# Graph attention's queries, edge scores and three projections as pairs of f16 parts, with scales from column lengths

## What was changed

The turned x, the three weight matrices, the queries, the even part of the scores, the scores and the turned sums are each kept as two f16 parts (a value and what its rounding leaves), where they were float32 or three bf16 parts. A projection adds three of the four products of parts. Each weight matrix is scaled by the length of its longest column, which is found once ahead of the first projection, and the scales are taken out again at later operations. The rest of x and of the turned sums is computed by VectorE from PSUM after ScalarE's copy, and TensorE waits for it. The count of edges per pair of nodes moves behind the first projections.

```diff
@@ -1506,31 +1506,35 @@
...
-        at_node = sb("at_node", [P, 2, EC, N], BF16)
-        pairs = sb("pairs", [P, EC, N * N], BF16)
-        gather = sb("gather", [P, EDGES], BF16)
+        at_node = sb("at_node", [P, 2, EC, N], F16)
+        pairs = sb("pairs", [P, EC, N * N], F16)
+        gather = sb("gather", [P, EDGES], F16)
+        all_ones = sb("l2_all_ones", [P, P])
+        lengths, limits, scales = (sb(f"l2_{k}", [P, n]) for k, n in (("lengths", 4), ("limits", 4), ("scales", 5)))
+        gain = sb("l2_gain", [P, 2])
+        w_halves = sb("l2_w_halves", [P, 2, 2, 3 * D + HEADS], F16)
...
-        xt = sb("l2_xt", [P, 2, P])
-        xqs, xq_rest = [sb(f"l2_xq{s}", [P, 3, D], BF16) for s in range(2)], sb("l2_xq_rest", [P, D])
+        xt = sb("l2_xt", [P, 2, 2, P], F16)
+        xqs = [sb(f"l2_xq{s}", [P, 2, D], F16) for s in range(2)]
...
-        score, rest = (leaky[j][:, :].rearrange("p (e r) -> p e r", e=EC) for j in range(2))
+        score = leaky[0][:, :].rearrange("p (e r) -> p e r", e=EC)
         by_row = leaky[2][:, :]
-        part = [sb(f"part{j}", [P, EC, P], BF16) for j in range(3)]
+        part = [sb(f"part{j}", [P, EC, P], F16) for j in range(2)]
...
+        products = ((0, 0), (0, 1), (1, 0))
+        X_SCALE = HALVES_TOP / D ** 0.5
...
-                mm.then_inc(count_out, 1)
-                pe.wait_ge(wa_in, 2)
+                pe.wait_ge(all_ones_in, 1)
+                pe.wait_ge(squares_in, 4)
+                for j in range(3):
+                    for c in range(2):
+                        pe.matmul(bank(3, 2)[:, j * D:(j + 1) * D], all_ones[:, :], squares[:, 2 * j + c, :],
+                                  start=c == 0, stop=c == 1)
+                for c in range(2):
+                    mm = pe.matmul(bank(2)[:, 0:HEADS], all_ones[:, :], value[:, 6, c * HEADS:(c + 1) * HEADS],
+                                   start=c == 0, stop=c == 1)
+                mm.then_inc(lengths_out, 1)
...
                 def queries_values(u):
-                    pe.wait_ge(xt_in, u + 1)
+                    pe.wait_ge(xt_rest_in, u + 1)
                     for j in range(2):
                         cols = slice(D, 2 * D) if j else slice(0, D + HEADS)
-                        for c in range(2):
-                            mm = pe.matmul(bank(0 if j else query_banks[u % 2])[:, cols], xt[:, c, :],
-                                           w["l2_wv"][:, c, :] if j else w["l2_wq"][:, c, :],
-                                           start=c == 0, stop=c == 1)
+                        of = slice(D + HEADS, 2 * D + HEADS) if j else slice(0, D + HEADS)
+                        for n, (a, b) in enumerate(products):
+                            for c in range(2):
+                                mm = pe.matmul(bank(0 if j else query_banks[u % 2])[:, cols], xt[:, a, c, :],
+                                               w_halves[:, b, c, of], start=n + c == 0, stop=n + c == 3)
                         mm.then_inc(v_out if j else q_out, 1)
 
                 def gathers(u):
                     xq = xqs[u % 2]
                     pe.wait_ge(xq_in, u + 1)
                     for c in range(2):
-                        for j in range(3):
+                        for j in range(2):
                             for b in range(2):
                                 rows_b = slice(b * N, (b + 1) * N)
                                 mm = pe.matmul(bank(2 + 2 * b + c), xq[rows_b, j, c * P:(c + 1) * P],
-                                               gather[rows_b, :], start=j == 0, stop=j == 2)
-                                if j == 2:
+                                               gather[rows_b, :], start=j == 0, stop=j == 1)
+                                if j:
...
-                    for j in range(3):
+                    for j in range(2):
                         for e in range(EC):
                             mm = pe.matmul(bank(k % 2), part[j][:, e, :], pairs[:, e, k * 512:(k + 1) * 512],
-                                           start=False, stop=j == 2 and e == EC - 1)
+                                           start=False, stop=j == 1 and e == EC - 1)
...
-                    for c in range(2):
-                        mm = pe.matmul(bank(6 + t % 2)[:, 0:D], yt[t % 2][:, c, :], w["l2_wo"][:, c, :],
-                                       start=c == 0, stop=c == 1)
+                    if not u:
+                        pe.wait_ge(w_in_halves, 4)
+                    for n, (a, b) in enumerate(products):
+                        for c in range(2):
+                            mm = pe.matmul(bank(6 + t % 2)[:, 0:D], yt[t % 2][:, a, c, :], w_halves[:, b, c, out_columns],
+                                           start=n + c == 0, stop=n + c == 3)
                     mm.then_inc(o_out, 1)
 
                 turn(0)
+                pe.wait_ge(w_in_halves, 3)
                 queries_values(0)
                 turn(1)
+                pe.wait_ge(nodes_in, 2 * EC)
+                for e in range(EC):
+                    mm = pe.matmul(bank(2)[0:N, 0:N], at_node[:, 0, e, :], at_node[:, 1, e, :],
+                                   start=e == 0, stop=e == EC - 1)
+                mm.then_inc(count_out, 1)
                 pe.wait_ge(gather_in, 1)
...
-                    nc.scalar.copy(xt[:, :, :], bank(0)[:, 0:D].rearrange("p (c r) -> p c r", c=2)).then_inc(xt_in, 1)
+                    act.activation(xt[:, 0, :, :], bank(0)[:, 0:D].rearrange("p (c r) -> p c r", c=2), ACT.Copy,
+                                   scale=X_SCALE).then_inc(xt_in, 1)
...
+                    act.activation(value[:, u % BT, :], bank(0)[:, D:2 * D], ACT.Copy, scale=1.0 / HALVES_TOP).then_inc(v_in, 1)
...
+                        nc.scalar.activation(leaky[GATHERED[j]][:, :], bank(2 + GATHERED[j]), ACT.Relu).then_inc(leaky_in, 1)
...
+                    nc.scalar.activation(x, x, ACT.Exp, scale=limits[:, 3:4]).then_inc(exp_in, 1)
...
-                    for b in range(2):
-                        nc.scalar.copy(yt[t % 2][:, :, b * N:(b + 1) * N],
-                                       bank(2 + 2 * b + t % 2)[:, 0:P].rearrange("p (c r) -> p c r", c=2))\
-                            .then_inc(yt_in, 1)
+                    nc.scalar.copy(by_batches(t, 0), sums_turned(t)).then_inc(yt_in, 1)
...
                 norm(0)
+                act.wait_ge(weights_in, 6 * 16)
+                for name, _, j in column_parts:
+                    act.activation(squares[:, 2 * j:2 * j + 2, :], w[name][:, :, 0:D], ACT.Square).then_inc(squares_in, 1)
+                act.activation(value[:, 6, 0:2 * HEADS].rearrange("p (k h) -> p k h", k=2), w["l2_heads"], ACT.Square)\
+                    .then_inc(squares_in, 1)
+                keep_turned_x(0)
+                act.wait_ge(found_in, 2)
+                act.activation(lengths[:, :], lengths[:, :], ACT.Sqrt).then_inc(lengths_in, 1)
                 norm(1)
-                keep_turned_x(0)
+                act.wait_ge(scales_in, 1)
+                for name, at, j in column_parts:
+                    act.activation(w_halves[:, 0, :, at], w[name][:, :, 0:D], ACT.Copy, scale=scales[:, j:j + 1])\
+                        .then_inc(w_high_in, 1)
...
+                def keep_turned_rest(u):
+                    dve.wait_ge(xt_in, u + 1)
+                    stt(xt[:, 1, :, :], bank(0)[:, 0:D].rearrange("p (c r) -> p c r", c=2), X_SCALE, xt[:, 0, :, :],
+                        ALU.mult, ALU.subtract).then_inc(xt_rest_in, 1)
+
                 def split_queries(u):
                     t, xq, queries = u % BT, xqs[u % 2], bank(query_banks[u % 2])
                     dve.wait_ge(q_out, u + 1)
-                    link(copy(xq[:, 0, :], queries[:, 0:D]))
-                    link(tt(xq_rest[:, :], queries[:, 0:D], xq[:, 0, :], ALU.subtract))
-                    link(copy(xq[:, 1, :], xq_rest[:, :]))
-                    go(ts(even[:, :].rearrange("p (c t h) -> p c t h", c=2, h=2)[:, :, t, :],
-                          queries[:, D:D + HEADS].rearrange("p (c h) -> p c h", c=2), LEAK, None, ALU.mult))
-                    link(tt(xq_rest[:, :], xq_rest[:, :], xq[:, 1, :], ALU.subtract))
-                    copy(xq[:, 2, :], xq_rest[:, :]).then_inc(xq_in, 1)
+                    go(ts(xq[:, 0, :], queries[:, 0:D], 1.0 / HALVES_TOP, None, ALU.mult))
+                    link(ts(even[:, :].rearrange("p (c t h) -> p c t h", c=2, h=2)[:, :, t, :],
+                            queries[:, D:D + HEADS].rearrange("p (c h) -> p c h", c=2), LEAK / (16 * X_SCALE), None, ALU.mult))
+                    stt(xq[:, 1, :], queries[:, 0:D], 1.0 / HALVES_TOP, xq[:, 0, :], ALU.mult, ALU.subtract)\
+                        .then_inc(xq_in, 1)
 
                 def clip_sums(u):
                     for j in (1, 3):
                         dve.wait_ge(gather_out, u * 4 + j + 1)
-                        ts(leaky[GATHERED[j]][:, :], bank(2 + GATHERED[j]), 0.0, 1 - LEAK, ALU.max, ALU.mult)\
```

(124 more changed lines are left out.)

## The program it belongs to

```python
Xq = (H @ W_lin.T).reshape(bt, n, h, dh)
Xv = (H @ W_val.T).reshape(bt, n, h, dh)
e = jnp.einsum('behd,hd->beh', jax.nn.leaky_relu(Xq[:, src] + Xq[:, dst], 0.2), a)
e = e + jnp.log(A0[src, dst] + EPS)[None, :, None]
# softmax of e over the edges of one src, then the weighted sum of Xv[:, dst] by src, as Y
return Y @ W_out.T
```

## The kernel as it stood

| What | us |
|---|---|
| time, median of 3 (lowest, highest) | 2667.86 (2665.83, 2668.26) |
| profiled execution: time, span | 2667.23, 2665.4 |
| granted TensorE clock, mean of the span | 0.921 of full |
| PE, DVE, ACT busy in the span | 2200.9, 1673.6, 1085.1 |
| 870 to 1430 us (attention): PE, DVE, ACT busy | 490.3, 365.3, 229.7 |
| clip of one bank on DVE (L1867), on ACT (L1754) | 0.690, 0.597 |
| DVE per tile in the output phase: add to X (L1970), statistics (L1959), aggregate (L1963) | 0.422, 0.416, 0.166 |
| DVE operations per dense chunk (L1875, L1876, L1879, L1887, L1888, L1889) | 0.692, 0.172, 0.692, 0.675, 0.199, 0.203 |
| first value projection of attention on PE (L1608, four passes, two products) | 1.91 |
| output phase on PE, steady: sums (L1664) and projection (L1675) of one tile | 0.46, 1.13, one tile in 1.45 |

### Profiler output for the unedited kernel

How to read it: one execution, slowest core, us unless ns; L and a number is a source line. 1 busy time by engine, 2 the same in 40 slices (tenths; PEclk the granted TensorE clock), 3 DMA queues, 4 the chain that set the end, 5 groups by cost and what they waited for, 6 DMA issues and landing times. The chain is left out here.

```text
span 2665.4 us, 36595 instructions
## 1 busy us (share of the span) xinstructions
PE 2200.9 (83%) x12594; PEld 1254.3 (47%) x12606; DVE 1673.6 (63%) x5037; ACT 1085.1 (41%) x2040; POOL 278.6 (10%) x291
## 2 busy tenths in 40 slices
PE   5666032398897689899898899899999999999988
PEld 3443022275544335454453677344445666544436
DVE  5666888785598785657565476665554444444437
ACT  2222000016674334435344444675444444433436
POOL 0000000000092001010101021342111000000000
PEclk9999556599996789989898999999999999999999
DMA  6000000000000000000000124100000000000003
GB/s 230 1 1 1 0 32 32 1 1 1 1 1 1 26 1 1 1 1 1 1 1 1 58 95 144 64 0 16 0 0 32 1 0 0 16 0 0 0 0 127
DMA packets 20823, 59.24 MB, mean 22 GB/s; under 512 B 3731, under 2 KB 12819, under 8 KB 16339
## 3 DMA queue, kind: packets, MB, share of 16 engines
q1 hardware_dynamic: 18582, 49.22, 5.3%
q0 software_dynamic: 2112, 8.39, 0.9%
HBM read 42.89 MB, written 14.71 MB: 22 GB/s over the span
## 5 line engine op out<-in xcount | busy, mean ns | idle before, releaser
L2142 ACT ACTIVATE gate<-ps,lstm_bias,lstm_scale 128x512 f32<-128x512 f32 (+1 forms) x504 | 353.1, 723 | 373.9 <-PE ps L2108 352.8
L2108 PE MATMUL ps<-state,wh 128*128 128x512 f16 (+1 forms) x1728 | 322.4, 346 | 0.0
L2097 PE MATMUL ps<-T,wx 128*128 x1392 | 304.4, 377 | 0.5 <-ACTq L2150 0.5
L2097 PE MATMUL ps<-T,wx_first 128*128 x1632 | 281.9, 331 | 14.2 <-ACTq L2131 9.6
L2108 PEld LDWEIGHTS ps<-state,wh 128*128 128x128 f16 x1728 | 168.8, 98 | 147.9
L2176 DVE TENSOR_TENSOR gate<-gate 128x512 f32<-128x512 f32 (+1 forms) x72 | 44.0, 611 | 294.0 <-ACT gate L2142 285.2
L2097 PEld LDWEIGHTS ps<-T,wx_first 128*128 128x128 f16 x1632 | 156.6, 96 | 136.8 <-issue 21.6
L2097 PEld LDWEIGHTS ps<-T,wx 128*128 128x128 f16 x1392 | 133.1, 96 | 168.6 <-issue 1.0
L2207 POOL COPY T<-state 128x512 f16 (+1 forms) x144 | 121.9, 909 | 791.5 <-DVE state L2191 791.5
L2189 DVE SCALAR_TENSOR_TENSOR gate<-gate 128x512 f32<-128x512 f32 (+1 forms) x144 | 102.2, 710 | 95.1 <-ACT gate L2152 95.1
L419 PE MATMUL ps<-tab,big 64*64 64x64 f32 x12 | 2.8, 337 | 154.2 <-DVE big L687 154.2
(11 more groups left out here) (481 smaller groups left out, 3946.2 us busy)
## 6 DMA issues: line engine op xcount, KB each, us to landing
split_raw<-in_l_split SPq DMA_DIRECT2D x14, 1024.0 KB, 4.9
X<-in_x POOLq DMA_DIRECT2D x4, 2048.0 KB, 23.5
x_turned<-in_x_t SPq DMA_DIRECT2D x4, 2048.0 KB, 18.4
out<-end_done SPq DMA_DIRECT2D x16, 512.0 KB, 2.9
split<-split_halves SPq DMA_DIRECT2D x6, 1024.0 KB, 4.8
wh<-split SPq DMA_DIRECT2D x3, 1024.0 KB, 4.8
wx<-split SPq DMA_DIRECT2D x2, 1024.0 KB, 6.4
l_w<-in_l_w SPq DMA_DIRECT2D x2, 512.0 KB, 10.7
```

The costliest lines, as they stand in the source:

```text
L2097: mm = pe.matmul(bank, w_x[:, a, k, col:col + P], x, start=k == 0 and a + b == 0, stop=t == 0 and k == 1 and a == 1)
L2108: mm = pe.matmul(gate_bank(c, q), w_h[:, a, k, col:col + P], state[last][:, b, k, 0:C], start=False, stop=k == 1 and a == 1)
L2142: ins = nc.scalar.activation(gate[c][q][:, 0:C], ps[:, (c * 4 + q) * 512:(c * 4 + q) * 512 + C], ACT.Tanh if q == 2 else ACT.Sigmoid, bias ...
```

## Forecast, written ahead of the run

It took a loop through ScalarE and VectorE to bound later query tiles, and VectorE the first block, dense chunks and output. Queries -44, chunks -15, splits -9, output +2, start +11 sum to -55 us: 2613 us, range 2592 to 2638.

## Timing with the edit

New time over old: 0.9694, so faster.

The changed kernel takes 2586.40 us (median of four, 2582.78 to 2586.83) against 2667.22: ratio 0.9694, 95% interval 0.9678 to 0.9711.

A forecast was written before the change was run, and what follows sets the result against it.

The forecast's parts named there:

- The price of a product: TensorE's projections: a 256-column product at 0.11 us, so a projection of six one-pass products takes 0.66 instead of 0.98.
- a loop: Later blocks' query tiles: hop 1.05, clips 1.4, scores 1.0, transpose 0.4, about 3.9 us; 38 us less on 48 tiles.
- the hops: Query tiles: turned x passes ScalarE (0.55 us), then VectorE (0.42) before the projection, longer than the gathers covering it (0.94).
- fewer splits: Wait between queries and dense chunks: three of five splits go, 2.3 us less per block out of 4.14, -9 in all.
- First block: First block's queries: VectorE, with its extra pair products, is the limit and drops about 0.5 us per tile, 6 us.
- the failed step: Output phase: VectorE gets 0.42 us more per tile and bounds it at about 1.5 us instead of 1.45, +2 us.
- the sum: Whole kernel: all forecast terms together, -55 us.
- Dense chunks: Dense phases: TensorE drops four products of 0.22 us, VectorE's six operations need about 2.9; 0.5 on 32 chunks, -15 us.
- Start: Ahead of the first projection: column lengths put squares, float32 sums at the low clock, a root and splits there, +11 us.
- The slower rival: Query phases: gaps from hops drop TensorE to 1.2 GHz, tiles some 6 us, end near 2710 us; chance of slower 0.05.

## Review

### Why the kernel became faster, and where the prediction missed

**Main cause.** Before the change TensorE set the pace of queries, dense chunks and output: it ran without a gap at 4.70 us per query tile, 3.45 per chunk and 1.45 per output tile, save in part of the first block. The change takes streaming passes from it. Of the 84 us between the two profiled executions, 59 came in the query stretches (with the split of the scores), 19 in the dense chunks and 15 in the output phases; about 7 were given back ahead of the first gather and 1 after attention. Each edge gather has two products where it had three. With a third product put back on TensorE, and VectorE's work untouched, the kernel took 2607.85 us, 21 more than 2586.40, and the three later blocks' queries took 6.1 us more each. With the query and value projections alone back in float32 it took 2602.46 (+16), with the output projection alone back in float32 2599.05 (+13, of which 9.5 are seen in the output phases). The third part of the dense products was not put back. That it is worth 0.87 us of TensorE per chunk is read from the traces (four products at 0.22), and only 0.54 of it was gained.

**The price of a product.** The prediction gave a 256-column f16 product 0.11 us from a 512-column one. Nearly right: twelve take 1.42 us, 0.118 each, against 0.486 for one in float32 (four in 1.94). The Trainium skill, FP8 and Floating Point Precision, section TensorE Precision Notes, gives true FP32 four passes through the array; the trace agrees, 4.1 times. Three products of halves instead of one float32 product thus save about a quarter of its time.

**Query tiles, later blocks.** The prediction put TensorE's work at 3.6 us per tile, but let a loop set 3.9: x turned passes ScalarE and then VectorE (two hops) before it is projected, and this was to last longer than the gathers that cover it. Measured were 3.79, with TensorE gap-free until the last two tiles. The gain of the stretches was right (-45.6 us against -45), but in part by luck: TensorE's own work was 0.2 larger than forecast, and the limit named did not bind. It took the hops as 1.05 us (its own rows, 0.55 and 0.42, give 0.97) and the gathers as 0.94; they are 0.94 and 1.00. So the hops end 0.06 us before TensorE wants their result, and the 6.1 us per block of the third gather product show that TensorE binds. Behind the last scores 1.9 us per block were won by fewer splits, where 2.3 were forecast.

**First block.** Forecast -8, measured -13.0 in the profiled execution, of which 1.5 behind the last scores. VectorE, busy 66.8 of these 73.35 us, holds TensorE in five of the 16 tiles, which take 4.5 to 5.5 us; the others take TensorE's 3.79. The prediction took 0.5 us per tile off VectorE, which was too little. The split of the queries, from its first operation to the end of the last, took 2.06 us (902.21 to 904.27) and takes 0.93 (909.42 to 910.35); with 0.34 for the rest of x that is 0.8 less, or 13 us in 16 tiles. This was read from the traces and not isolated by a run: with the query and value projections in float32, and the VectorE operation for the rest of x gone, the block took 73.58 us, but both engines' work had changed.

**Output phase: the failed step.** The prediction let VectorE become the limit at about 1.5 us per tile once it had one more operation of 0.42, and put the four phases at +2 us. A tile took 1.15 us instead of 1.45, and the phases won 15. That is 17 of the 29 us by which the sum missed the profiled executions (27 by the medians). Its 1.5 is about the sum of the recorded durations of four operations (0.42 + 0.42 + 0.42 + 0.17). Operations that do not wait for one another start before the last has ended: here 0.33 to 0.39 us apart though each is recorded with 0.41 to 0.47. The trace of the kernel before shows it in this very phase: the statistics start at 1029.46, 0.34 us after the addition to X, which is recorded with 0.42. One more such operation per tile made the tile 0.29 us longer, not 0.41 (2601.06 us). Two of six products fewer on TensorE left 2586.84 us, with VectorE alone at 1.11 per tile: the added operation costs VectorE 0.33, and TensorE's slower 1.15 hides 0.04 of it. Linked operations, of which each waits by a semaphore for the last one's result, do not overlap: before the change each step of the split of the queries began 0.46 us after a 0.42 us step:

```profile
902.21 0.42 DVE L1856 CAST l_xq<-ps 128x256 bf16<-128x256 f32 x1
902.66 0.42 DVE L1857 TENSOR_TENSOR l_xq_rest<-ps,l_xq 128x256 f32<-128x256 f32 x1
903.12 0.29 DVE L1858 CAST l_xq<-l_xq_rest 128x256 bf16<-128x256 f32 x1
```

The Trainium skill, VectorE: DVE Perf Modes, section The DRAIN you can't avoid, says that the next operation does not start until the pipe is empty, and that one that is not held starts earlier; the second half is what this trace shows.

**Dense chunks.** Forecast 2.9 us per chunk at VectorE's pace, measured 2.91 in the steady part, but the agreement is luck. VectorE's own round is 2.53 (measured with the clamp out of the way); the other 0.38 is the clamp (the 128x8 operation that bounds each node's largest score from below), which stood beside GpSimd's multiplication once the chunks came closer, and waited for its end. With the largest score kept in PSUM, from where the clamp reads it, it took 0.17 again and the kernel 2577.58 us, 9 less, of which 7 are seen in the dense phases. The Trainium skill, SBUF — State Buffer, section Who interferes with whom, says that a tensor_scalar in a two-port mode and a GpSimd instruction share an exclusive port pair. The trace agrees in that the clamp ends 0.04 us after the multiplication; in which mode the clamp ran, no run here shows.

**Start.** Forecast +11, measured +5.3. The lengths, root and splits delayed the first projection from 5.20 to 12.81 us after attention's first product, 7.6 instead of 11. From there to the first gather it took 2.3 us less, which the sum had left out: the f16 projections are shorter, and the clock rose earlier (0.97 granted from 901.73 to 906.23, against 0.60 in the last 5.8 us ahead of the first gather before the change). The +2.0 ahead of it is no effect of the change that can be told from the spread: 0.6 was there when the layer before ended, then attention's first product waited for the load of a weight matrix, and it started anywhere from 882.9 to 885.6 us in kernels that are equal up to there.

**When the clock rises** differs between executions, and this is probably why the profiled execution of the changed kernel is shorter than its others, which have no trace. Two kernels that are equal in the first block, the changed one (first line) and that with the largest score in PSUM (second line), differ in their first gathers:

```profile
906.23 1.04 PE L1644 MATMUL ps<-gather,l_xq 64*128 64x512 f16 x8
907.17 1.89 PE L1645 MATMUL ps<-gather,l_xq 64*128 64x512 f16 x8
```

The granted clock was 0.50 of 2.4 GHz from 903.27 to 911.68 us in the second, and 1.00 from 906.23 to 910.02 in the first. The stretch from attention's first product to the first gather took 20.61 us in the one and 22.94 in the other, and the first block 73.35 and 75.69. So in an execution like the second the start costs 7.6 us and the first block wins 10.7.

**The slower rival** did not come. By it TensorE, waiting for the hops, was to fall to the 1.2 GHz level for much of the query phases, which would end near 2710 us. TensorE had no gap in the steady tiles of the later blocks, and 1039.8 to 1103.1 us shows a granted clock of 1.00.

**Open.** No run isolates the first block's gain or the third part of the dense products, and what made the clock rise late in some executions was not tried.

### What to carry to other kernels

Cost a busy VectorE by the starts of successive operations in the timeline, not by the sum of durations: operations that do not wait for one another overlapped by some 0.08 us each here, and linked ones started 0.04 us after the end of the last. Three half-precision products cost about three quarters of one float32 product where TensorE sets the pace, and the rest of the operand is free only while VectorE has that time. After a phase has become shorter, look again for operations whose mean duration grew; they now stand beside something else.

### What was not expected of the hardware

A clamp of eight elements per partition took 0.557 us instead of 0.172 when it met a GpSimd multiplication of 1.04 us, and 0.17 beside the same multiplication when its input lay in PSUM. A 256-column VectorE operation recorded as 0.42 us let the next one start after 0.34.
